# The inputs of a selective scan: two phases over the chunks, or one pipeline

## The diff under test

x and z of a chunk go one after the other through one pair of banks, each copied out by ScalarE. The step size has four banks of its own, shared with its correction. All engines walk one loop of rounds; in round i a stage that is k behind works on chunk i - k. Silu is taken in place in SBUF after the last round.

```diff
--- before.py
+++ after.py
@@ -1346,14 +1346,22 @@
         rest = [sb(f"rest{i}", [96, CH]) for i in range(2)]
         size, e, log, fix = pair("size"), pair("e"), pair("log"), pair("fix")
         zero_set, sel_step, exp_done, vstep = sem("z"), sem("se"), sem("ex"), sem("vs")
-        xz_ready, x_copied, z_copied, bc_ready, cut = sem("xz"), sem("xc"), sem("zc"), sem("br"), sem("cu")
+        x_ready, z_ready, x_copied, z_copied, bc_ready, cut, z_gated = (
+            sem(n) for n in ("xr", "zr", "xc", "zc", "br", "cu", "zg"))
         v_ready, v_read, abs_done, e_done, squared, log_done, fix_step, added = (
             sem(n) for n in ("v", "r", "a", "e", "q", "l", "f", "d"))
         NCUT, NFIX = 5, 4
         SMALL = 2.0 ** -6
-        BANK_X, BANK_Z, BANK_BC, BANK_V, BANK_F = 0, 2, 4, 0, 4
+        BANK_IN, BANK_BC, BANK_V = 0, 2, 4
         at = lambda c: slice(c * CH, (c + 1) * CH)
-        fixing = lambda c: ps[:, BANK_F + 2 * (c % 2):BANK_F + 2 * (c % 2) + 2, :]
+        fixing = lambda c: ps[:, BANK_V + 2 * (c % 2):BANK_V + 2 * (c % 2) + 2, :]
+
+        def rounds(stages):
+
+            for i in range(NCH + 4):
+                for behind, stage in stages:
+                    if 0 <= i - behind < NCH:
+                        stage(i - behind)
 
         with nc.Block() as block:
             @block.gpsimd
@@ -1378,14 +1386,20 @@
 
             @block.tensor
             def _(pe):
-                def enter(c):
+                def enter_x(c):
                     if c:
-                        pe.wait_ge(x_copied, c)
                         pe.wait_ge(z_copied, c)
-                    for k in range(4):
-                        last = nc.tensor.matmul(ps[:, BANK_X + k, :], L1A(w, "W_in")[:, k * P:(k + 1) * P], hT[:, at(c)],
+                    for k in range(NH):
+                        last = nc.tensor.matmul(ps[:, BANK_IN + k, :], L1A(w, "W_in")[:, k * P:(k + 1) * P], hT[:, at(c)],
                                                 start=True, stop=True)
-                    last.then_inc(xz_ready, 1)
+                    last.then_inc(x_ready, 1)
+
+                def enter_z(c):
+                    pe.wait_ge(x_copied, c + 1)
+                    for k in range(NH):
+                        last = nc.tensor.matmul(ps[:, BANK_IN + k, :], L1A(w, "W_in")[:, (NH + k) * P:(NH + k + 1) * P],
+                                                hT[:, at(c)], start=True, stop=True)
+                    last.then_inc(z_ready, 1)
 
                 def b_and_c(c):
                     pe.wait_ge(x_copied, c + 1)
@@ -1398,10 +1412,7 @@
 
                 def step_size(c):
                     if c >= 2:
-                        pe.wait_ge(v_read, c - 1)
-                    else:
-                        pe.wait_ge(x_copied, NCH)
-                        pe.wait_ge(z_copied, NCH)
+                        pe.wait_ge(fix_step, NFIX * (c - 1))
                     for half in range(NH):
                         for k in range(NH):
                             last = nc.tensor.matmul(ps[:, BANK_V + 2 * (c % 2) + half, :],
@@ -1410,25 +1421,23 @@
                     last.then_inc(v_ready, 1)
 
                 pe.wait_ge(g["l1a_loaded"], 16)
-                for c in range(NCH):
-                    enter(c)
-                    if c:
-                        b_and_c(c - 1)
-                b_and_c(NCH - 1)
-                for c in range(NCH):
-                    step_size(c)
+                rounds(((0, enter_x), (2, step_size), (0, enter_z), (1, b_and_c)))
 
             @block.scalar
             def _(act):
+                nc.scalar.preload_act_table_set("natural_log_exp_and_others")
                 act.wait_ge(g["l1a_loaded"], 16)
                 nc.scalar.activation(t["neg_a"][:, :], L1A(w, "A_log"), ACT.Exp).then_inc(exp_done, 1)
                 nc.scalar.activation(tmp[:, :], L1A(w, "gate"), ACT.Exp, scale=-1.0).then_inc(exp_done, 1)
-                nc.scalar.preload_act_table_set("silu_and_others")
-                for c in range(NCH):
-                    act.wait_ge(xz_ready, c + 1)
-                    nc.scalar.activation(t["sz"][:, :, at(c)], ps[:, BANK_Z:BANK_Z + 2, :], ACT.Silu).then_inc(z_copied, 1)
-                nc.scalar.preload_act_table_set("natural_log_exp_and_others")
                 act.wait_ge(zero_set, 2)
+
+                def keep_x(c):
+                    act.wait_ge(x_ready, c + 1)
+                    nc.scalar.activation(t["xs"][:, :, at(c)], ps[:, BANK_IN:BANK_IN + NH, :], ACT.Copy).then_inc(x_copied, 1)
+
+                def keep_z(c):
+                    act.wait_ge(z_ready, c + 1)
+                    nc.scalar.activation(t["sz"][:, :, at(c)], ps[:, BANK_IN:BANK_IN + NH, :], ACT.Copy).then_inc(z_copied, 1)
 
                 def read(c):
                     side = c % 2
@@ -1451,17 +1460,17 @@
                 def logs(c):
                     side = c % 2
                     act.wait_ge(e_done, c + 1)
-                    if c < 2:
-                        act.wait_ge(cut, NCUT * NCH)
+                    act.wait_ge(v_read, c + 1)
                     nc.scalar.activation(fixing(c), e[side][:, :, :], ACT.Square, bias=third[:, 0:1]).then_inc(squared, 1)
                     if c >= 2:
                         act.wait_ge(added, 2 * (c - 1))
                     nc.scalar.activation(log[side][:, :, :], e[side][:, :, :], ACT.Ln, bias=1.0).then_inc(log_done, 1)
 
+                rounds(((0, keep_x), (3, logs), (2, read), (0, keep_z), (2, decay)))
+                nc.scalar.preload_act_table_set("silu_and_others")
+                act.wait_ge(z_copied, NCH)
                 for c in range(NCH):
-                    read(c)
-                    decay(c)
-                    logs(c)
+                    nc.scalar.activation(t["sz"][:, :, at(c)], t["sz"][:, :, at(c)], ACT.Silu).then_inc(z_gated, 1)
 
             @block.vector
             def _(dve):
@@ -1474,10 +1483,6 @@
                 gate_at = mod_col(1, GA, 0)
                 nc.vector.tensor_scalar(t["gain"][:, :], mod[:, gate_at:gate_at + B], tmp[:, 0:1], None,
                                         ALU.mult).then_inc(vstep, 1)
-
-                def keep_x(c):
-                    dve.wait_ge(xz_ready, c + 1)
-                    nc.vector.tensor_copy(t["xs"][:, :, at(c)], ps[:, BANK_X:BANK_X + 2, :]).then_inc(x_copied, 1)
 
                 def pieces(c):
 
@@ -1511,13 +1516,7 @@
                         dve.wait_ge(added, 2 * (c - 2) + 1)
                     nc.vector.scalar_tensor_tensor(fix[c % 2][:, :, :], x, SMALL, f, ALU.is_lt, ALU.mult).then_inc(fix_step, 1)
 
-                for c in range(NCH):
-                    keep_x(c)
-                    if c:
-                        pieces(c - 1)
-                pieces(NCH - 1)
-                for c in range(NCH):
-                    correct(c)
+                rounds(((2, pieces), (3, correct)))
 
 
 def scan(nc, g, t):
```

## The computation

```python
xz = jnp.einsum('bld,ed->ble', x, W_in)
x_ssm, z = jnp.split(xz, 2, axis=-1)              # 256 channels each
B_mat = jnp.einsum('bld,nd->bln', x_ssm, W_B)
C_mat = jnp.einsum('bld,nd->bln', x_ssm, W_C)
dt = jax.nn.softplus(jnp.einsum('bld,ed->ble', x_ssm, W_dt) + b_dt)
y = _selective_scan(x_ssm, A, B_mat, C_mat, dt)
y = y + x_ssm * D[None, None, :]
y = y * jax.nn.silu(z)
```

## Baseline

| | |
|---|---|
| median of 3 runs | 2719.28 us (2718.63 to 2724.11) |
| the profiled execution: time, span | 2724.92 us, 2723.1 us |
| busy share of the span: PE, DVE, ACT, POOL | 85%, 70%, 49%, 37% |
| first matmul of the stage starts (timeline) | 1177.25 us |
| first matmul of the second phase starts | 1225.50 us |
| first table load of `scan` | 1281.59 us |
| one chunk to the next, first phase (L1429 to L1429) | 5.15 us |
| one chunk to the next, second phase (L1437 to L1437) | 5.38 us |
| the five operations of one cut (1193.09 to 1196.11) | 3.02 us |
| PE, DVE, ACT, POOL busy in 1172 to 1225 (53 us) | 48.26, 35.05, 17.20, 15.98 us |
| PE, DVE, ACT, POOL busy in 1225 to 1280 (55 us) | 29.47, 44.04, 42.91, 36.44 us |

### One profiled run, no edit

How to read it: one execution, slowest core, us unless ns; L and a number is a source line. 1 busy time by engine, 2 the same in 40 slices (tenths; PEclk the granted TensorE clock), 3 DMA queues, 4 the chain that set the end, 5 groups by cost and what they waited for, 6 DMA issues and landing times. The chain is left out here.

```text
span 2723.1 us, 45585 instructions
## 1 busy us (share of the span) xinstructions
PE 2322.0 (85%) x14170; PEld 1163.8 (43%) x14170; DVE 1906.2 (70%) x2979; ACT 1343.7 (49%) x2916; POOL 1006.3 (37%) x911
## 2 busy tenths in 40 slices
PE   7399999998699999985877777768999797999887
PEld 3144444443444344331232323224666543666643
DVE  6787777773444444477998888967888535888833
ACT  4266666666422222237555454545666423666632
POOL 4411111112400000036666666656666324666511
PEclk9699999999599999987999999988999898999989
DMA  4300000000000000000000000010111000111101
GB/s 156 91 16 28 24 26 28 24 25 1 12 0 0 0 0 0 0 1 0 0 0 1 0 0 0 0 66 20 29 31 31 21 0 12 30 29 29 29 5 31
DMA packets 45034, 54.23 MB, mean 20 GB/s; under 512 B 8400, under 2 KB 36048, under 8 KB 44496
## 3 DMA queue, kind: packets, MB, share of 16 engines
q1 hardware_dynamic: 44880, 52.26, 7.0%
HBM read 25.63 MB, written 9.44 MB: 13 GB/s over the span
## 5 line engine op out<-in xcount | busy, mean ns | idle before, releaser
L832 DVE TENSOR_REDUCE at_pm<-ps 128x1 f32<-128x512 f32 (+3 forms) x768 | 383.9, 551 | 106.0 <-PE ps L662 67.4
L798 ACT ACTIVATE at_p<-ps 128x512 f32<-128x512 f32 (+3 forms) x768 | 336.3, 489 | 178.9 <-PE ps L684 126.4
L1679 POOL TENSOR_TENSOR sc_seen<-hT 128x1024 f32<-128x1024 f32 x128 | 301.0, 2352 | 185.9 <-DVE hT L1735 156.9
L1735 DVE TENSOR_TENSOR_SCAN hT<-sc_decay,ps 128x1024 f32<-128x1024 f32 x128 | 292.6, 2286 | 18.9 <-ACT sc_decay L1643 12.3
L1580 PE MATMUL ps<-sc_seen,ident 128*128 128x512 f32 x512 | 263.5, 639 | 37.1 <-POOL sc_seen L1679 27.5
L662 PE MATMUL ps<-at_k,at_q 125*128 125x512 bf16 (+3 forms) x768 | 251.4, 330 | 42.4 <-DMA at_k<-qk_parts 33.9
L681 PE MATMUL ps<-at_q,at_k 128*128 128x512 bf16 (+3 forms) x768 | 247.1, 327 | 3.0 <-ACT at_p L798 2.4
L1279 ACT ACTIVATE mi_gate<-ps,w_odd 128x512 f32<-128x512 f32 (+1 forms) x136 | 93.6, 688 | 312.5 <-PE ps L1228 296.2
L1648 ACT ACTIVATE hT<-ps 128x1024 f32<-128x1024 f32 x128 | 131.1, 1024 | 219.9 <-POOL sc_seen L1679 129.8
L2056 ACT ACTIVATE la_p<-ps,la_nm 128x128 f32<-128x128 f32 x512 | 182.5, 382 | 113.5 <-DVE la_nm L2114 113.5
L1304 DVE SCALAR_TENSOR_TENSOR mi_up<-ps,w_odd,mi_gate 128x512 f32<-128x512 f32 x128 | 96.0, 750 | 173.1 <-ACT mi_gate L1279 173.1
(11 more groups left out here) (297 smaller groups left out, 4897.2 us busy)
## 6 DMA issues: line engine op xcount, KB each, us to landing
la_vs<-la_v SPq DMA_DIRECT2D x128, 128.0 KB, 2.3
qk_parts<-pj_piece SPq DMA_DIRECT2D x56, 128.0 KB, 2.4
w_odd<-in_w_l1f SPq DMA_DIRECT2D x1, 4361.0 KB, 13.9
at_k<-qk_parts SPq DMA_DIRECT2D x32, 128.0 KB
w_odd<-in_w_l0f SPq DMA_DIRECT2D x1, 3313.5 KB, 16.1
at_q<-qk_parts SPq DMA_DIRECT2D x32, 96.0 KB
resid<-in_x SPq DMA_DIRECT2D x4, 512.0 KB, 7.1
at_q<-qk_parts SPq DMA_DIRECT2D x32, 64.0 KB
```

What stands on the lines that cost most here:

```text
L798: nc.scalar.activation(probs[pv_of(c, kt) % 3][:, h, lo:CH], ps[:, BANK_S2 + u % RING, 0:CH - lo], ACT.Exp, scale=HD0 ** -0.5).then_inc(p_ ...
L832: nc.vector.tensor_reduce(part_max[side][:, c, h * TPC + qt % TPC, k0 // CH:k0 // CH + 1], ps[:, BANK_S1 + u % SCORES, 0:n], axis=AX.X, op ...
L1679: nc.gpsimd.tensor_tensor(seen[n % 2][:, :], state[n % 2], c_rows[n % 2], ALU.mult).then_inc(weighed, 1)
L1735: nc.vector.tensor_tensor_scan(state[n % 2], decay[n % 2][:, :], flat(BANK_PUSH), 0.0, ALU.mult, ALU.add).then_inc(scanned, 1)
```

## On the chip

New time over old: 1.0028, so close to no change.

The changed kernel takes 2728.98 us (median of 7 runs, 2723.72 to 2734.19) against 2723.10 for the kernel before on the same chip (7 runs): a ratio of 1.0028, 95% interval 1.0016 to 1.0041. A second set of runs, 11 against 15, gave 2726.84 against 2722.33, a ratio of 1.0016, 1.0007 to 1.0025. The change makes the kernel slower, by 0.28% in the one set and 0.16% in the other; the two intervals together reach from 0.07 to 0.41%.

What follows compares the result with a forecast made beforehand. VectorE, its cut held behind GpSimd's adds, was to bound the stage: six rounds of 10.7 us plus start and end gave 1286.7 against 1281.3, 5.4 us later. It said 6 us later: 2725.5 us, range 2714 to 2732.

Steps and rivals of the forecast that it cites:

- a small VectorE operation on SBUF is held while GpSimd runs: In the overlapped stage, a small VectorE operation reading and writing SBUF waits for GpSimd's end; cut 5.6 us.
- the two casts from SBUF: In VectorE's cut, two casts of 0.42 us, wanted beside GpSimd's adds, wait until 2.4 and about 5.2 us.
- the sum: Stage end: first correction at about 1207.5, then 5.1, six rounds of 10.7, 5.1 and 4.8: 1286.7, 5.4 us later.
- VectorE's round of 10.7 us: In the overlapped stage, VectorE's round with the held cut of 5.6 us takes 10.7 us, for six rounds.
- The branch in which the second add goes ahead of the held cast: In the cut, GpSimd's second add goes before the held cast, costing 0.7 us more a round; hence 6 us later.
- The start: From the stage's start at 1177.2 us, as timed before the change, to the first correction at about 1207.5.
- The total: Whole kernel: 6 us later, 2725.5 us, range 2714 to 2732; slower was given 0.53.
- The strongest rival: Casts not held beside an add, rounds stay 9.0 us, kernel takes 2715 us; faster by over 0.2% was given 0.16.
- the handshake of the pipeline: In each overlapped round, x, step size, reads, copy of z and next x take about 9.0 us.

Runs made afterwards that it cites:

- eight in a row: The two-phase kernel before, with eight GpSimd operations on scratch tiles right after the selects of the first phase, beside the cuts; 2724.24 us in a single execution.

## Afterwards

### Why the prediction was right, and which terms were off

The main cause is the hold of VectorE behind GpSimd: an operation of VectorE has begun and is kept waiting until GpSimd's ends. The change lays the cut of B and C, the five VectorE operations that split them into bf16 pieces, beside GpSimd's two adds, and while an add runs, one cast and one subtraction of the cut wait for its end. The cut grew from 3.0 to 6.0 us in six of eight chunks, and VectorE, busy 53.0 of 54.2 us over five rounds, made the round 10.87 us. With nothing but the adds moved behind the cut, the round was 8.84 us and the kernel took 2712.85 us against 2721.78 for the kernel before, a ratio of 0.9971 (0.9960 to 0.9982), where the change as it stands has 1.0028 (1.0016 to 1.0041) and, in a second set of runs, 1.0016 (1.0007 to 1.0025).

- That a small VectorE operation on SBUF is held while GpSimd runs: right. The prediction read it from two rows of the kernel before, where an operation on 128x4 elements lasted 3.71 us and ended with a GpSimd select. The profile after has the cast at 1.43 us instead of 0.42, ending 0.28 us after an add.
- Which two operations are held: half wrong. The prediction named the two casts from SBUF. The trace has the first cast and then the subtraction between them, whose two inputs both lie in SBUF (2.75 us instead of 0.68); it takes up the wait for the second add, and the last cast runs free at 0.41. Either way the cut ends behind the second add, at 6.0 us where 5.6 were forecast, so the sum hardly moved.
- VectorE's round of 10.7 us: right, 10.87 measured. The branch in which the second add goes ahead of the held cast, and a round costs 0.7 us more, did not occur: the cast got in at the first gap each time.
- The start: 3.0 us too long. The first correction was put, without a working, 30.3 us behind the first matmul (1177.2 to 1207.5); it came 27.3 us behind (1174.08 to 1201.34). So the stage took 107.6 us, 3.2 more than before, where the sum gave 5.4 more. In a second profile of the same kernel the start was 29.1 us and the stage 109.4, mostly because the four matmul records of the first chunk's z took 3.64 us at a granted clock of 0.54 instead of 1.98 at full speed.
- The total: 6 us later was forecast, 5.9 and 4.5 were measured in two sets of runs, and the two profiled stages grew by 3.2 and 5.1. That the first set agrees to a tenth is luck: the sum itself gave 5.4, with a start that was too long, and the step from there to 6 was for the branch that did not occur. In absolute time 2725.5 us was forecast and 2728.98 measured; the forecast set out from the median of three runs, 2719.28, where seven gave 2723.10. The last one or two microseconds are not settled; the part of the span outside the stage spreads over 7 us between profiles.
- The strongest rival, that nothing is held and the kernel gains some 4 us: nothing bears out its condition, since two operations of the cut are held, and its size was too small. With the adds moved out of the cut's way the stage shrank by 10.3 us (94.0 against 104.4) and the median by 8.9. The prediction had the round about right (9.0 us for the handshake of the pipeline; 8.84 measured, with TensorE busy 44.1 of 44.4 us). What it missed is the start, 27.2 us there instead of 30.3, and the last two rounds, 7.9 us each, when x and z of all chunks had been made.

The Trainium skill, page "SBUF — State Buffer", section "Who interferes with whom", says that VectorE and GpSimd share a pair of SBUF ports as an exclusive lock, for VectorE's operations in a two-port mode, which a cast can enter, and for those with two SBUF inputs while GpSimd reads SBUF. The traces agree: a cast from SBUF and the subtraction of two SBUF tiles were held (1.43 and 2.75 us), the operations with an input in PSUM were not (0.69 us beside an add, and 1.23 us beside one in the kernel with the adds moved). No run shows in which mode the casts ran. The same section of the Trainium skill says that a blocked operation waits for the whole instruction of the other, and the ends of the held operations, right behind the ends of the adds, agree too.

### What to carry to other kernels

Before two phases are overlapped, look at which pairs of engines have never run side by side: an operation keeps its time in the new place only if its neighbours let it. By these traces, VectorE operations from SBUF to SBUF, or on two SBUF tiles, belong beside work of TensorE and ScalarE, and GpSimd's work beside VectorE operations that read PSUM; here one wait that moved GpSimd by half a round was worth 13.6 us of the stage (107.6 to 94.0). A held operation shows as busy time, so compare the mean duration of the same form with that in a quiet stretch, and not the idle columns.

### What the runs showed of the hardware that was not expected

A subtraction of only 32x512 elements with both inputs in SBUF waits for GpSimd as a cast does: 2.75 us beside an add of 2.44, 0.68 alone. Where GpSimd runs operations back to back, the waiting VectorE operation got in at the first boundary each time: with eight in a row, one every 2.07 us from 1192.60 on, three operations of a cut took 1.42, 2.26 and 2.00 us and ended at 1194.77, 1197.07 and 1199.10, each just behind the next boundary (some 1194.7, 1196.7 and 1198.8). The adds themselves lost next to nothing (2.40 us instead of 2.36 for the second one).

A GpSimd operation that only writes SBUF seems to hold VectorE as well, though no experiment was made on it: in the kernel before, a memset at the stage's start ran from 1177.24 to 1180.75, and two VectorE operations from SBUF to SBUF, of 128x32 and 128x1 elements, that began at 1178.86 and 1178.96 both ended at 1180.79.
